# A third score bank, earlier projections, dummy matmuls in the routings and a GpSimd drain in a two-layer gated cross-attention and expert kernel

## What was changed

In the first attention the first pass uses three `psA` banks in rotation; `psND` has one bank instead of two, and the result is turned in `psQK`, the bank of the q and k projections. TensorE therefore waits for the copy of the previous batch's result before it weighs the next one. The q and k projections move from four to five batches ahead (in the first step, four and five), from the third quarter of a step to the fourth. All batch loops of the first attention are unrolled. Both routings get a bank `psW` and dummy matmuls of 512 columns, 14 at the start and one per block. GpSimd drains after the last scatter of each expert stage.

```diff
-        psA = [m.psum(f"psA{i}", [P, 2, D]) for i in range(2)]
+        psA = [m.psum(f"psA{i}", [P, 2, D]) for i in range(SCORE_BANKS)]   # SCORE_BANKS = 3
...
-        psND = [m.psum(f"psND{i}", [P, 2, D]) for i in range(2)]
+        psND = m.psum("psND", [P, 2, D])
+        turned = psQK
...
+        def score_bank(b, c):
+            return psA[(16 * b.j + c) % SCORE_BANKS]
...
-            all_batches(sp, step)
+            batch_by_batch(step)
...  (GpSimd, step(b))
-                if not n4.known_past(NB):
+                if b.j == 0:
                     split_qk(n4)
                 if not n2.known_past(NB):
                     split_max(n2)
+                if not n5.known_past(NB):
+                    split_qk(n5)
                 if not n4.known_past(NB):
                     split_v(n4)
...  (ScalarE)
-                nc.scalar.activation(raw[:, v], psND[v][:], ACT.Copy).then_inc(raw_ready, 1)
+                nc.scalar.activation(raw[:, v], psND[:], ACT.Copy).then_inc(raw_ready, 1)
...  (VectorE, step(b))
                     maxima(n2, (11, 12, 13))
+                if not n5.known_past(NB):
+                    bias_qk(n5)
+                if not n2.known_past(NB):
+                    maxima(n2, (14,))
...  (TensorE)
             def project_qk(b):
-                if not (first_turn(b) and b.u == 0):
-                    pe.wait_ge(qk_biased, b.after(1, 0))
+                if b.j > 0:
+                    pe.wait_ge(qk_biased, b.j)
+                if b.j > 5:
+                    pe.wait_ge(x_added, b.j - 5)
...  (a_half)
+                if x == 0 and 16 * b.j + c >= SCORE_BANKS:
+                    pe.wait_ge(a_max, 16 * b.j + c + 1 - SCORE_BANKS)
...  (b_and_a)
-                    pe.wait_ge(a_max, n2.after(16, c - 1))
...  (weigh, first of a batch)
-                        pe.wait_ge(x_added, b.after(1, ADD_FREE - 1))
+                        if b.j > 0:
+                            pe.wait_ge(raw_ready, b.j)
...  (turn_raw)
+                pe.wait_ge(qk_biased, min(b.j + 6, NB))
+                if b.j > 0:
+                    pe.wait_ge(x_added, b.j)
...  (third: between the chunks of the last quarter)
-                    if project and i == 1:
+                    if i == 1 and not n5.known_past(NB):
+                        project_qk(n5)
+                    if i == 2 and not n4.known_past(NB):
                         project_v(n4)
...  (routing, TensorE)
+            def stay_awake(times):
+                for _ in range(times):
+                    nc.tensor.matmul(psW[:], keep.ident_bf[:], keep.ones_bf[:].unsqueeze(1).broadcast_to([P, 4, P]),
+                                     start=True, stop=True)
+
+            stay_awake(14)
             transpose(0)
             for b in range(NB):
                 if b + 1 < NB:
                     transpose(b + 1)
                 pe.wait_ge(xT_ready, b + 1)
+                stay_awake(1)
...  (tiles, GpSimd)
+            nc.gpsimd.drain()
             joined.add_last(pool)
```

More of the change, by code:

```diff
@@ L30 @@
 U = 4
+SCORE_BANKS = 3
 NE = 16
@@ L68, in all_batches, with batch_by_batch @@
         body(Batch(NB // U - 1, u))
[L71 to L79, removed]
+def batch_by_batch(body):
+    for j in range(NB):
+        body(Batch(j // U, j % U))
 class Memory:
@@ L273, in attention0 @@
         block = ctx.enter_context(nc.Block())
-        AV_FREE, EXP_FREE, ADD_FREE, MAX_FREE = 16, 2, 2, 2
+        AV_FREE, EXP_FREE, MAX_FREE = 16, 2, 2
+        def score_bank(b, c):
+            return psA[(16 * b.j + c) % SCORE_BANKS]
         def first_turn(b):
@@ L434, in step @@
             def step(b):
-                n2, n4 = b.ahead(2), b.ahead(4)
-                if not n4.known_past(NB):
+                n2, n4, n5 = b.ahead(2), b.ahead(4), b.ahead(5)
+                if b.j == 0:
                     split_qk(n4)
@@ L439, in step @@
                     split_max(n2)
+                if not n5.known_past(NB):
+                    split_qk(n5)
                 if not n4.known_past(NB):
                     split_v(n4)
-            all_batches(pool, step)
+            batch_by_batch(step)
         @block.scalar
@@ L480, in evacuate_raw @@
                     act.wait_ge(raw_T, b.after(1, -1))
-                nc.scalar.activation(raw[:, v], psND[v][:], ACT.Copy).then_inc(raw_ready, 1)
+                nc.scalar.activation(raw[:, v], psND[:], ACT.Copy).then_inc(raw_ready, 1)
             def step(b):
                 more = not b.ahead(1).known_past(NB)
-                if not b.ahead(4).known_past(NB):
-                    load_context(b.ahead(4))
+                if not b.ahead(5).known_past(NB):
+                    load_context(b.ahead(5))
                 for c in range(H0):
@@ L497, in step @@
                         evacuate_raw(before(b))
+            load_context(Batch(1, 0))
             write_max(Batch(0, 0))
@@ L501, in _ @@
             read_max(Batch(0, 0))
-            all_batches_first_apart(act, step)
+            batch_by_batch(step)
             evacuate_raw(Batch(NB // U - 1, U - 1))
@@ L506, in _ @@
         def _(dve):
-            dve.sem_inc(x_added, ADD_FREE)
             def split_mask():
@@ L546, in maxima @@
                     tt, e, k = chunk(c)
-                    nc.vector.tensor_reduce(nm[:, v, tt, 4 * k + e:4 * k + e + 3:2], psA[c % 2][:], AX.X, ALU.max,
+                    nc.vector.tensor_reduce(nm[:, v, tt, 4 * k + e:4 * k + e + 3:2], score_bank(b, c)[:], AX.X, ALU.max,
                                             negate=True).then_inc(a_max, 1)
             def normalise(b):
-                v = b.u % 2
-                ps = psND[v][:].rearrange("p a (h w) -> p a h w", w=2 * HD0)
+                ps = turned[:].rearrange("p a (h w) -> p a h w", w=2 * HD0)
                 dve.wait_ge(raw_T, b.after(1, 1))
@@ L567, in add @@
                 xj = keep.x[:, b.j, :]
-                nc.vector.tensor_tensor(xj, psND[b.u % 2][:, 0, :], xj, ALU.add).then_inc(x_added, 1)
+                nc.vector.tensor_tensor(xj, turned[:, 0, :], xj, ALU.add).then_inc(x_added, 1)
             def bias_first(u):
@@ L587, in step @@
             def step(b):
-                n2, n3, n4 = b.ahead(2), b.ahead(3), b.ahead(4)
+                n2, n3, n4, n5 = b.ahead(2), b.ahead(3), b.ahead(4), b.ahead(5)
                 if not n2.known_past(NB):
                     maxima(n2, (8, 9))
-                if not n4.known_past(NB):
+                if b.j == 0:
                     bias_qk(n4)
@@ L595, in step @@
                     maxima(n2, (10,))
-                if not (isinstance(b.t, int) and b.j == 0):
+                if b.j > 0:
                     add(before(b))
@@ L602, in step @@
                 if not n2.known_past(NB):
-                    maxima(n2, (14, 15))
+                    maxima(n2, (15,))
                 if not n3.known_past(NB):
@@ L608, in _ @@
             dve.wait_ge(mask_gated, 1)
-            all_batches_first_apart(dve, step)
+            batch_by_batch(step)
             add(Batch(NB // U - 1, U - 1))
-            dve.wait_ge(x_added, NB + ADD_FREE)
+            dve.wait_ge(x_added, NB)
         @block.tensor
@@ L644, in a_half @@
                 r, p = rows_of(e), 2 * k + x
-                done = nc.tensor.matmul(psA[c % 2][:, x, :], qstk[r, b.u, p, tt * P:tt * P + P], kstk[r, b.u, p, :],
+                if x == 0 and 16 * b.j + c >= SCORE_BANKS:
+                    pe.wait_ge(a_max, 16 * b.j + c + 1 - SCORE_BANKS)
+                done = nc.tensor.matmul(score_bank(b, c)[:, x, :], qstk[r, b.u, p, tt * P:tt * P + P], kstk[r, b.u, p, :],
                                         start=True, stop=True)
@@ L650, in a_chunk @@
             def a_chunk(b, c):
-                first = isinstance(b.t, int) and b.j == 0
                 if c == 0:
                     pe.wait_ge(stack_loaded[b.u], b.t * 128 + 128)
-                if not (first and c < 2):
-                    pe.wait_ge(a_max, b.after(16, c - 1))
                 for x in range(2):
@@ L672, in b_and_a @@
                 pe.wait_ge(b_exp, b.after(16, c - 1 + EXP_FREE))
-                if n2:
-                    if c == 0:
-                        pe.wait_ge(stack_loaded[n2.u], n2.t * 128 + 128)
-                    pe.wait_ge(a_max, n2.after(16, c - 1))
+                if n2 and c == 0:
+                    pe.wait_ge(stack_loaded[n2.u], n2.t * 128 + 128)
                 h = head(c)
@@ L692, in weigh @@
                         pe.wait_ge(v_masked, b.after(1, 1))
-                        pe.wait_ge(x_added, b.after(1, ADD_FREE - 1))
+                        if b.j > 0:
+                            pe.wait_ge(raw_ready, b.j)
                     pe.wait_ge(b_exp, b.after(16, 4 * q + 4 + EXP_FREE))
                 for i in range(4):
-                    last = nc.tensor.matmul(psND[v][32 * i:32 * i + 32, q // 2, :], vpad[:, b.u, st, head(4 * q + i), :],
```

(22 more changed lines are left out.)

## The computation

```python
x = x + tanh(g_xattn[0]) * L0_xattn(layernorm(x), ctx, mask, mask, ...)   # 16 heads of 8, 256 x 256 scores
x = x + tanh(g_ffn[0])   * L0_ffn(layernorm(x), ...)                      # 16 experts, top 2
x = x + tanh(g_xattn[1]) * L1_xattn(layernorm(x), ctx, ...)               # 16 heads of 16
x = x + tanh(g_ffn[1])   * L1_ffn(layernorm(x), ...)                      # 16 experts, top 4
# L0_xattn: q = Wq@target + bq; k = Wk@source + bk; v = Wv@source + bv
#   dot = q.k / sqrt(8), masked;  out = softmax(dot) * mask @ v
# ffn: logits = x @ router; the top experts' outputs, weighted by their softmax
```

## Where the time went without the edit

| | |
|---|---|
| measured time, median of 3 | 1119.79 us (1119.43 to 1120.23) |
| profiled execution, its own time / its span | 1119.77 / 1118.0 us |
| PE, DVE, ACT, POOL busy, whole span | 803.5, 778.4, 559.7, 509.8 us |
| 180 to 220 us (first attention): PE, DVE, ACT, POOL busy of 40 us | 34.64, 33.64, 25.40, 16.98; granted clock 1.00 |
| 320 to 330 us (routing, layer 0): PE, DVE busy of 10 us | 10.00, 0.77; granted clock 0.50 |
| 770 to 790 us (routing, layer 1): PE, DVE busy of 20 us | 15.04, 9.04; granted clock 0.50 |

### Profiler output for the unedited kernel

How to read it: one execution, slowest core, us unless ns; L and a number is a source line. 1 busy time by engine, 2 the same in 40 slices (tenths; PEclk the granted TensorE clock), 3 DMA queues, 4 the chain that set the end, 5 groups by cost and what they waited for, 6 DMA issues and landing times. The chain is left out here.

```text
span 1118.0 us, 22011 instructions
## 1 busy us (share of the span) xinstructions
PE 803.5 (72%) x6146; PEld 542.9 (49%) x6147; DVE 778.4 (70%) x2011; ACT 559.7 (50%) x1471; POOL 509.8 (46%) x590
## 2 busy tenths in 40 slices
PE   1588888888862876630668888866339999999950
PEld 1223333332361654420335555546218999999940
DVE  7888878888159221165758888745886878888858
ACT  2046666666722433333277887852125656565532
POOL 5623344440022677753314535412145666666634
PEclk9569999999955899965789999965559999999985
DMA  7846656653052333361000000003922222222339
GB/s 238 181 94 130 138 117 133 125 121 68 3 188 59 94 102 99 102 194 38 7 15 15 21 14 14 1 1 114 411 93 67 92 91 87 91 89 89 86 121 301
DMA packets 107016, 113.06 MB, mean 101 GB/s; under 512 B 10704, under 2 KB 97632, under 8 KB 106208
## 3 DMA queue, kind: packets, MB, share of 16 engines
q1 hardware_dynamic: 91056, 76.46, 24.6%
q0 software_dynamic: 12288, 33.57, 9.8%
q10 hardware_dynamic: 3616, 2.36, 1.0%
HBM read 76.12 MB, written 36.24 MB: 100 GB/s over the span
## 5 line engine op out<-in xcount | busy, mean ns | idle before, releaser
L547 DVE TENSOR_REDUCE a_nm<-a_psA 128x2 f32<-128x512 f32 x256 | 167.8, 686 | 41.4 <-PE a_psA L645 39.2
L491 ACT ACTIVATE a_E<-a_psB 128x512 f32<-128x512 f32 x256 | 146.1, 597 | 91.6 <-PE a_psB L680 67.2
L1867 PE MATMUL L_t_psG<-L_t_xT,L_t_wtile 128*128 128x128 f32 x1280 | 160.2, 279 | 1.8 <-ACT L_t_xT L1659 1.5
L1867 PEld LDWEIGHTS L_t_psG<-L_t_xT,L_t_wtile 128*128 128x128 f32 x1280 | 154.7, 194 | 13.9 <-issue 10.0
L1630 POOL DMA_INDIRECT L_results<-L_t_y,L_target x128 | 127.6, 997 | 72.0 <-DVE L_t_y L1797 53.2
L1624 POOL DMA_INDIRECT L_t_x<-L_normed,L_source x128 | 124.6, 973 | 58.8 <-PE L_t_psX L1855 33.3
L680 PE MATMUL a_psB<-a_qstk,a_kstk 60*128 60x256 bf16 x512 | 97.1, 283 | 30.6 <-DMA a_kstk<-a_stack 11.9
L891 POOL TENSOR_TENSOR a_kexp<-a_kT,a_headmask 128x1024 f32<-128x1024 f32 x32 | 60.0, 1897 | 110.5 <-DVE a_kT L1037 84.1
L645 PE MATMUL a_psA<-a_kstk,a_qstk 60*128 60x256 bf16 x512 | 105.3, 301 | 5.9 <-DVE a_nm L547 3.3
L950 ACT ACTIVATE a_E<-a_S,a_nmax 128x128 f32<-128x128 f32 x256 | 98.7, 389 | 2.5 <-DVE a_rden L1066 2.5
L1686 ACT ACTIVATE L_t_wtile<-L_wup 128x1024 f32 x80 | 83.5, 1045 | 23.5 <-issue 14.1
(11 more groups left out here) (243 smaller groups left out, 1691.3 us busy)
## 6 DMA issues: line engine op xcount, KB each, us to landing
L_t_rows<-L_results SPq DMA_DIRECT2D x24, 512.0 KB, 4.7
a_stack<-a_hi SPq DMA_DIRECT2D x32, 192.0 KB, 2.4
a_qstk<-a_stack SPq DMA_DIRECT2D x32, 192.0 KB
a_kstk<-a_stack SPq DMA_DIRECT2D x32, 192.0 KB
a_stack<-a_mid SPq DMA_DIRECT2D x32, 128.0 KB, 2.2
L_normed<-L_r_xn SPq DMA_DIRECT2D x2, 2048.0 KB, 8.9
L_wdown<-in_L_down SPq DMA_DIRECT2D x1, 4096.0 KB, 34.9
L_wup<-in_L_up SPq DMA_DIRECT2D x1, 3072.0 KB, 17.8
```

The source lines that it names most:

```text
L491: nc.scalar.activation(E[:, c % 8], psB[c % 2][:], ACT.Exp, scale=SCALE0).then_inc(b_exp, 1)
L547: nc.vector.tensor_reduce(nm[:, v, tt, 4 * k + e:4 * k + e + 3:2], psA[c % 2][:], AX.X, ALU.max, negate=True).then_inc(a_max, 1)
L1867: last = nc.tensor.matmul(psG[b.u][:, f * P:f * P + P], wtile[:, b.u % 2, k, f * P:f * P + P], xT[:, b.u % 2, k, :], start=(k == 0), stop= ...
```

## Expected

The prediction took VectorE to set the pace in layer 0's attention, its 36.7 us of score waits being the ceiling. It summed 1119.8 - 18 (attention) - 10 (dummies) - 0 (drain) = 1092 us, between 1073 and 1109.

## On the chip

Faster: a run takes 1.5% less time than it did.

The changed kernel takes 1101.12 us (median), the kernel before 1119.47 us: ratio 0.9846, 95% interval 0.9822 to 0.9870, 18.4 us less. Single executions of the changed kernel lie between 1095.66 and 1115.67 us, those of the kernel before between 1117.85 and 1121.26; the three longest of the changed kernel count as slow and are left out of the ratio. The experiment with the attention alone shows one thing that can make such a spread, TensorE's clock in the last batches.

The account below looks back on a forecast made before the run.

Parts of the forecast that it names:

- 18 us from the attention: First attention, layer 0: half of VectorE's 36.7 us of waits for first-pass scores comes back, 18 us, net of the copy wait.
- 10 from the dummies: Both routings: dummies hold TensorE's clock, 6 us less over 16 blocks, 5 us per layer remaining behind the layer norm.
- 0 from the drains: Expert stage ends: the drain stands behind work that waits for the scatters anyway, so it changes 0 us.
- a chance of 0.87: Whole kernel: chance given to faster, 0.87, against same 0.04 and slower 0.09.
- 0.8 forecast: Both routing loops: a block with its dummy takes about 0.8 us if the dummies hold the clock, instead of 1.18.
- TensorE's 5.41 us of idle time ahead of the loop: Both routings: TensorE waits 5.41 us for normalised rows, and fourteen dummies fit into that idle time.
- the 0.4 us which the prediction itself named: Routings, slower case (1132 us; slower 0.09): clock stays low, 16 dummies add some 0.4 us each per layer, 13 us.
- The stacks: First attention: projecting a batch earlier starts stack transfers earlier, taking most of TensorE's 11.9 us of waits.
- The single accumulator: First attention: weighing must wait for the previous result's copy, some 0.8 us, 14 times, 11 us if nothing hides it.
- the third score bank hides most of it: First attention: a third bank lets TensorE run one chunk further ahead and should hide most of the 11 us copy wait.

## Afterwards

### Why the total came close and its parts did not

**The measured outcome has three parts of about the same size.** Put alone on the kernel before, the GpSimd drains gave 6.1 us (ratio 0.9936), the dummy matmuls of the routings 6.2 us (0.9939) and the change of the first attention 6.5 us (0.9941). They add up to 18.8 us; all together gave 18.4. The prediction was 1092 us with a range of 1073 to 1109; 1101 lies in it. It reckoned with 18 us from the attention, 10 from the dummies and 0 from the drains, 28 in all: two terms were too large, and the third was missed. That the total is off by only 9 us is in part luck. The two terms that were counted gave 12.7 us, and the drains, which were not, made up for some of the rest. The kernel also became faster by only 1.5%, not by the 2% or more to which the prediction gave a chance of 0.87.

**The drain was put at 0, and at the end of layer 0 this step was wrong.** The reasoning was that it stands behind work that waits for the scatters anyway. Without a drain, however, GpSimd stood 9.65 us and VectorE 8.62 us at the barrier between the layers, with nothing beside it, until 28 us behind the last scatter. With the drain GpSimd stands 8.01 us right behind that scatter, while the results are loaded: the first row that it adds was ready at 484.41 us, its first addition began at 486.30. Its additions thus start 1.9 us later behind the scatter than before, and the gap at the barrier falls to 3.24 us for GpSimd and 1.81 for VectorE. The kernel with the drains alone shows that this is the cause: VectorE's gap 1.82 us, 6.1 us less, while with the dummies alone or the attention's change alone the gap stayed at 8.6 us. At the end of the second layer the step held: with the drains alone GpSimd stood 6.38 us there, against 6.29 before. What GpSimd does in the 8 us no run here shows. The Trainium skill says under "When to use GPSIMD" of "GPSIMD Engine Reference" that cores of GpSimd itself generate the descriptors of a transfer issued through it; whether that is the work that ends late stays open.

**The dummies were forecast at 5 us per layer and gave 3.1.** The mechanism was right: in the loop over the 16 blocks the clock is 1.00, where it had been 0.50, and a block takes 0.83 us instead of 1.18 (0.8 forecast). The start of the loop was mis-sized. TensorE's 5.41 us of idle time ahead of the loop were taken as free for the 14 dummies. But most of that time passes before the dummies may start, since they stand behind the wait for the router's weights (3.45 us of idle time in the changed kernel). They then run mostly at the low clock, for 5.64 us, 0.40 us each; that is the 0.4 us which the prediction itself named for a dummy at the low clock, and 14 of them do not fit into 5.41 us. So the first block of layer 0 begins 3.5 us later than it did, and the loop, 5.6 us shorter, gives back 2 us net in that profile. With the dummies alone, and the 14 first ones ahead of the wait, the kernel took 1110.72 us instead of 1113.13. The Trainium skill, "TensorE: Matmul & The Clock Gate", section "What's actually happening", has the low clock as the default that activity releases; the trace agrees for the loop with one 512-column matmul per block (1.00), while the loop without them, transposes and 16-column products that kept TensorE busy for 10.00 of 10 us, stayed at 0.50. What the 14 and what the one per block do for the clock was not tried apart.

**The attention was forecast at 18 us, half of the 36.7 us for which VectorE waits for first-pass scores, and gave 6.5.** These waits fell by 7.8 us only, to 28.9. Three steps stand behind the forecast.

- The stacks. That earlier projections take away TensorE's wait for them was right: 11.9 us before, none after. That this becomes time was wrong. With the early projections alone (two score banks, two accumulators) the wait was 0.3 us and the kernel took 1118.67 us, no change that can be told.
- The single accumulator, the bank in which TensorE sums the weighed values: it now has to wait until ScalarE has copied the previous result out. This was put at 0.8 us a batch and cost 0.63 us, 13 times between 60 and 280 us. That the third score bank hides most of it was only partly right: with the copy moved ahead by one exponential that wait was gone, and an undisturbed batch took 13.9 us instead of 14.4.
- The waits that took the place of the others. This was missed, and it is the largest. ScalarE waits for the maxima of the next batch to land and issues their read, for 1.45 us, between two exponentials. In the changed kernel TensorE waits 18.4 us for exponentials where it waited 6.0. In five batches the maxima landed so late that TensorE stood for 1.4 to 1.5 us at once. Three of these stops were followed by some us at half clock, in batches of 16.7 us, and two were not, in batches of 15.1 and 15.2 us, against 14.4 undisturbed. With that read two exponentials later, and nothing else changed, the kernel took 1093.09 us instead of 1101.12 and every batch from the first to the eleventh stayed at or below 14.4 us. So 8.0 of the 11.5 us by which the attention fell short lay in ScalarE's order of work. An estimate from the batches agrees: 0.75 us for each of five stops and 1.6 us more for each of three falls of the clock, 8.5 us.

In the last two batches, too, the clock is not safe: in one execution of the attention's change alone it was at 0.50 from 276 to 306 us, and these batches took 11.9 us longer than in the profile of the whole change. With the read later the timed executions lay within 0.6 us of each other; why the clock then holds in the last batches as well was not tried by itself.

**What is open.** Whether the stack transfers are what makes the maxima land late in some batches was not tried. The third bank's worth is not shown: with three and two banks the medians differ by 2.6 us and the intervals overlap. What the unrolled loops do by themselves was not tried either, nor were the later read and the earlier copy put together; alone the earlier copy took 1100.49 us, as stops of up to 2.3 us for the same read took back what the shorter batches gave.

### What to carry to other kernels

When a wait goes, look in the trace for the next one on the same engine before you book its time: here 11.9 us of waits for transfers went, and 12.4 us more of waits for ScalarE came. An engine that waits for a transfer and issues the next one between two pieces of its real work can stop everybody behind it; put such a step where its transfer has landed already (8.0 us here, for one number changed). And read the gaps at stage ends: here a drain moved most of GpSimd's stop from a barrier, where nothing ran, to a place where loads ran beside it, and gave 6.1 us.

### What was not expected of the hardware

At the end of layer 0 GpSimd stood for 8.01 and 8.34 us behind its last scatter where a drain was put (in the whole change and with the drains alone), and 9.65 us at the barrier where none was; at the end of layer 1 the drain made no such difference (6.38 against 6.29 us). In the first attention, stops of TensorE of 1.4 to 1.5 us between busy stretches were followed by the lower clock in three of five cases. In one of them TensorE was busy for 0.54 of 2 us from 147 us on; the clock was 1.00 until 150 us and 0.50 from 151 us on.
